# Splitting the softmax probabilities on GpSimd, and building the layer-1 weights column by column

## The diff under test

GpSimd takes over the whole split, with one operation more (the normalised probabilities are written to a tile of their own); VectorE keeps masking, maximum and reciprocal. Of the weights, rows 0 to 31 stay row by row on VectorE; rows 32 to 95 and 96 to 159 are two blocks of 64 column instructions on VectorE, of which the second is spread over steps up to 7; rows 160 to 255 are 64 columns on GpSimd, 42 ahead of the first split and 8 more ahead of each later one. TensorE waits for whole blocks. The junk tile has 3 buffers in place of 4.

```diff
-WE_ROWS = 88
-WE_EARLY, WE_START = 32, 60
+WE_EARLY, WE_SECOND, WE_ROWS = 32, 96, 160
+SLICES_BEFORE = 42
-JUNK = 4
+JUNK = 3
-SOFTMAX_OPS = [[[0], [1], []], [[2], [3], [4]], [[5, 6], [], []]]
+SOFTMAX_OPS = [[[0], [1], []], [[2], [], []], [[], [], []]]
...
+            def split_parts(n):
+                b = n % 2
+                pool.wait_ge(rinv_ready, n + 1)
+                if n >= 1:
+                    pool.wait_ge(parts_ready, n)
+                nc.gpsimd.tensor_scalar(high[:, :], pr[:, b, :], rinv[:, b:b + 1], par[:, NOT0_AT:NOT0_AT + 1],
+                                        ALU.mult, ALU.mult).then_inc(split, 1)
+                nc.gpsimd.tensor_scalar(norm[:, :], pr[:, b, :], rinv[:, b:b + 1], 1.0,
+                                        ALU.mult, ALU.mult).then_inc(split, 1)
+                pool.wait_ge(split, 4 * n + 2)
+                nc.gpsimd.tensor_tensor(rest[:, :], norm[:, :], high[:, :], ALU.add).then_inc(split, 1)
+                pool.wait_ge(split, 4 * n + 3)
+                nc.gpsimd.tensor_scalar(middle[:, :], rest[:, :], par[:, IS2_AT:IS2_AT + 1], 1.0,
+                                        ALU.mult, ALU.mult).then_inc(split, 1)
+                pool.wait_ge(split, 4 * n + 4)
+                if n >= 2:
+
+                    pool.wait_ge(bc_done, 2 * QUADS * (n - 1))
+                nc.gpsimd.tensor_tensor(parts[:, b, :], rest[:, :], middle[:, :], ALU.add).then_inc(parts_ready, 1)
...
+            done = 0
+            for place in range(2 * LAST_STEP):
+                for n in range(NCH):
+                    if place == 2 * l3_step(n) + 1:
+
+                        upto = min(H, SLICES_BEFORE + 8 * n)
+                        for h in range(done, upto):
+                            weights(h)
+                        done = upto
+                        split_parts(n)
+                for k in helped_at(place // 2, place % 2):
+                    products(k)
...
-                if 4 * k < WE_ROWS:
+                if 4 * k < WE_EARLY:
                     pe.wait_ge(we_rows, k + 1)
+                elif 4 * k == WE_EARLY:
+                    pe.wait_ge(we_block, 1)
+                elif 4 * k == WE_SECOND:
+                    pe.wait_ge(we_block, 2)
                 elif 4 * k == WE_ROWS:
                     pe.wait_ge(we_slice, 1)
...
+            def columns(r0, r1, h0, h1):
+                for h in range(h0, h1):
+                    ins = nc.vector.tensor_scalar(we[:, r0:r1, h], q_t[:, r0:r1], w4[:, h:h + 1], w_key[:, h:h + 1],
+                                                  ALU.mult, ALU.add)
+                if h1 == H:
+                    ins.then_inc(we_block, 1)
...
-            for k in range(WE_EARLY // 4, WE_START // 4):
-                weights(k)
+            columns(WE_EARLY, WE_SECOND, 0, H)
             convert_mask(0, 2)
-
-            later = {3: [(weights, 15), (weights, 16)], 4: [(weights, 17), (weights, 18)],
-                     5: [(convert_mask, 2, 5), (weights, 19)], 6: [(weights, 20), (weights, 21)],
+            columns(WE_SECOND, WE_ROWS, 0, 16)
+
+            later = {3: [(columns, WE_SECOND, WE_ROWS, 16, 28)], 4: [(columns, WE_SECOND, WE_ROWS, 28, 40)],
+                     5: [(convert_mask, 2, 5)], 6: [(columns, WE_SECOND, WE_ROWS, 40, 52)],
+                     7: [(columns, WE_SECOND, WE_ROWS, 52, H)],
                      9: [(convert_mask, 5, 9)], 13: [(convert_mask, 9, NCH)]}
```

More of the change, by code:

```diff
@@ L166, in build_program @@
         high = sb("high", [P, S], BF16)
+        norm = sb("norm", [P, S])
         rest = sb("rest", [P, S])
@@ L199, in build_program @@
         we_rows = sem("we_rows")
+        we_block = sem("we_block")
         we_slice = sem("we_slice")
@@ L209, in build_program @@
         exp_done = sem("exp_done")
+        rinv_ready = sem("rinv_ready")
         split = sem("split")
@@ L257, in _, with weights, products @@
             pool.wait_ge(w1_ready, 2)
-            for h in range(H):
+            def weights(h):
                 ins = nc.gpsimd.tensor_scalar(we[:, WE_ROWS:, h], q_t[:, WE_ROWS:], w4[:, h:h + 1], w_key[:, h:h + 1],
                                               ALU.mult, ALU.add)
-            ins.then_inc(we_slice, 1)
-            for x, k in enumerate(HELPED):
-                n = UNITS[k][0]
+                if h == H - 1:
+                    ins.then_inc(we_slice, 1)
+            def split_parts(n):
[16 more added lines that the diff above has]
+                nc.gpsimd.tensor_tensor(parts[:, b, :], rest[:, :], middle[:, :], ALU.add).then_inc(parts_ready, 1)
+            def products(k):
+                x, n = HELPED.index(k), UNITS[k][0]
                 pool.wait_ge(help_copied, x + 1)
@@ L318, in exps @@
                 act.wait_ge(max_ready, n + 1)
+                if n >= 2:
+                    act.wait_ge(parts_ready, n - 1)
                 nc.scalar.activation(pr[:, n % 2, :], sc[:, n % 2, :], ACT.Exp, bias=nmax[:, n % 2:n % 2 + 1],
@@ L479, in weights @@
                     ins = nc.vector.scalar_tensor_tensor(out=we[:, r, :], in0=w4, scalar=q_t[:, r:r + 1],
-                                                         in1=w_key_ps if 4 * k < WE_EARLY else w_key[:, :],
+                                                         in1=w_key_ps,
                                                          op0=ALU.mult, op1=ALU.add)
                 ins.then_inc(we_rows, 1)
+            def columns(r0, r1, h0, h1):
[4 more added lines that the diff above has]
+                    ins.then_inc(we_block, 1)
             for k in range(WE_EARLY // 4):
@@ L520, in softmax @@
                     nc.vector.tensor_reduce(nmax[:, b:b + 1], sc[:, b, :], AX.X, ALU.max, negate=True).then_inc(max_ready, 1)
-                elif op == 2:
+                else:
                     dve.wait_ge(exp_done, n + 1)
[L523 to L537, removed]
+                    nc.vector.reciprocal(rinv[:, b:b + 1], rsum[:, b:b + 1]).then_inc(rinv_ready, 1)
             def sum_rows(k):
```

## What the kernel has to compute

```python
q = jnp.broadcast_to(query[:, None, :], keys.shape)          # 2048 x 200 x 128
att_input = jnp.concatenate([q, keys, q - keys, q * keys], axis=-1)
h1 = jax.nn.relu(jnp.einsum('bsk,kh->bsh', att_input, W1) + b1)   # 512 -> 64
h2 = jax.nn.relu(jnp.einsum('bsh,hg->bsg', h1, W2) + b2)          # 64 -> 64
scores = (jnp.einsum('bsg,go->bso', h2, W3) + b3)[..., 0]
scores = jnp.where(mask == 0, NEG_INF, scores)
weights = jax.nn.softmax(scores, axis=-1)
output = jnp.einsum('bs,bsd->bd', weights, keys)
```

## Where the time went without the edit

| | |
|---|---|
| time, median of 3 runs | 157.64 us (157.48 to 158.49) |
| profiled execution, span | 156.3 us (cores: 151.5 to 156.3) |
| busy: PE, DVE, ACT, POOL | 124.4, 133.0, 102.4, 48.3 us |
| DVE `sum_rows` L550, 238 of 128x200 | 73.2 us |
| DVE split: high L526, rest L530, middle L534, parts L537, 16 each | 6.7, 6.8, 5.6, 6.2 us |
| DVE weights L479, 32 rows early, 56 rows later | 6.2, 14.6 us |
| POOL weight columns L259, 64 of 128x168 | 36.0 us |

### Its profile

How to read it: one execution, slowest core, us unless ns; L and a number is a source line. 1 busy time by engine, 2 the same in 40 slices (tenths; PEclk the granted TensorE clock), 3 DMA queues, 4 the chain that set the end, 5 groups by cost and what they waited for, 6 DMA issues and landing times.

```text
span 156.3 us, 5052 instructions; the slowest of 8 cores (151.5 to 156.3 us)
## 1 busy us (share of the span) xinstructions
PE 124.4 (80%) x1291; PEld 59.9 (38%) x1291; DVE 133.0 (85%) x696; ACT 102.4 (65%) x277; POOL 48.3 (31%) x86
## 2 busy tenths in 40 slices
PE   5657494897599997989698989898898989878250
PEld 1234143353334453535353534444454535333010
DVE  1999935979988599999989898889889898988793
ACT  0455544669154785868586959495959586864894
POOL 7999999999500000000000000000000000003593
PEclk9999958699655999999999999999999999997555
DMA  4999989999997291656565747392830000000000
GB/s 114 218 311 343 138 174 423 300 303 325 331 333 279 59 321 62 193 228 216 209 210 214 252 173 264 157 324 101 288 154 2 4 2 0 4 0 2 4 2 17
DMA packets 3723, 27.58 MB, mean 176 GB/s; under 512 B 576, under 2 KB 832, under 8 KB 1984
## 3 DMA queue, kind: packets, MB, share of 16 engines
q1 hardware_dynamic: 3552, 27.22, 54.2%
q10 hardware_dynamic: 144, 0.04, 0.1%
HBM read 27.13 MB, written 0.13 MB: 174 GB/s over the span
## 4 chain that ended last, share of the span: by engine, by line
DVE 33%; issue 21%; PE 16%; DMA 12%; ACT 6%; SPq 4%; DVEq 3%; POOL 2%; ACTq 1%; POOLq 0%
DVE junk L550 18%; DMA ring<-keys 12%; PE ps L396 6%; PE ps L408 4%; DVE sc L517 3%; DVE rest L530 3%; PE ps_b L430 3%; DVE middle L534 3%; DVE high L526 3%; DVE nmax L520 2%; POOL h L273 2%; ACT pr L319 2%; SPq L226 2%; PE ps_b L445 2%; DVEq L549 2%
## 5 line engine op out<-in xcount | busy, mean ns | idle before, releaser
L550 DVE SCALAR_TENSOR_TENSOR junk<-ring,ps_b 128x200 f32<-128x200 f32 x238 | 73.2, 357 | 3.3 <-PE ps_b L445 1.6
L396 PE MATMUL ps<-ring,we 128*64 128x200 f32 x512 | 57.8, 359 | 8.4 <-DMA ring<-keys 4.8
L295 ACT ACTIVATE h<-ps,bias 128x200 f32<-128x200 f32 x128 | 46.4, 429 | 16.6 <-PE ps L396 16.0
L396 PEld LDWEIGHTS ps<-ring,we 128*64 128x64 f32 x512 | 34.9, 143 | 27.2 <-issue 22.9
L273 POOL TENSOR_TENSOR h<-h,ring 128x200 f32<-128x200 f32 x14 | 8.5, 633 | 104.3 <-ACT h L328 104.3
L259 POOL TENSOR_SCALAR we<-par,w_key 128x168 f32<-128x168 f32 x64 | 36.0, 667 | 0.3 <-DVE w_key L474 0.3
L305 ACT ACTIVATE h<-ps,par 128x400 f32<-128x400 f32 x64 | 34.4, 590 | 2.5 <-PE ps L408 2.3
L408 PE MATMUL ps<-h,par 64*64 64x400 f32 x256 | 31.9, 553 | 0.2 <-ACT h L305 0.2
L445 PE MATMUL ps_b<-parts,sel 32*128 32x200 bf16 x246 | 23.4, 263 | 4.1 <-DVE junk L550 3.9
L430 PE MATMUL ps_b<-h,w_sb 128*32 128x200 f32 x240 | 14.6, 364 | 11.3 <-DVE junk L550 10.8
L445 PEld LDWEIGHTS ps_b<-parts,sel 32*128 32x128 bf16 x246 | 7.5, 94 | 32.5 <-issue 32.5
(11 more groups left out here) (35 smaller groups left out, 52.8 us busy)
## 6 DMA issues: line engine op xcount, KB each, us to landing
ring<-keys SPq DMA_DIRECT2D x13, 1600.0 KB, 8.1
ring<-keys SPq DMA_DIRECT2D x4, 800.0 KB, 16.2
ring<-keys SPq DMA_DIRECT2D x4, 400.0 KB, 6.7
mask_sb<-mask SPq DMA_DIRECT2D x4, 150.0 KB
par<-params SPq DMA_DIRECT2D x1, 256.0 KB, 2.8
out<-out_t SPq DMA_DIRECT2D x2, 64.0 KB, 4.9
par<-params ACTq DMA_DIRECT2D x1, 37.0 KB, 3.0
```

The lines of the kernel that those rows point to most:

```text
L295: ins = nc.scalar.activation(h1[:, t % 2, j, u * S:(u + 1) * S], ps_1[k % 2][:, u * S:(u + 1) * S], ACT.Relu, bias=bias1[:, 2 * k + u:2 * ...
L396: mm = pe.matmul(ps_1[k % 2][half * H:(half + 1) * H, u * S:(u + 1) * S], we[:, r, :], ring[:, n % RING, i * S:(i + 1) * S], start=True, s ...
L550: nc.vector.scalar_tensor_tensor(out=junk[:, m % JUNK, :], in0=ring[:, n % RING, i * S:(i + 1) * S], scalar=1.0, in1=bank[:, j * S:(j + 1) ...
```

## Expected

VectorE was taken to set the pace at 7.47 us per chunk, with TensorE close behind and the limit after the change. 157.6 less 5.5 for the chunks plus 2 for the start gave 154.1; predicted 154.0 us, range 149.5 to 158.5.

## Timing with the edit

Change in run time: +5.4%.

The changed kernel takes 166.34 us (median of 5 runs, 164.01 to 166.88) against 157.64 us: a ratio of 1.054 (95% interval 1.048 to 1.061). It is slower by about 5%.

What follows compares the result with a forecast made beforehand.

Steps and rivals of the forecast that it cites:

- a net loss of 2 us for the start: Start of the kernel: first chunk's probabilities 2 to 4 us later, part of it coming back; 2 us added to the sum.
- the first block of 64 columns: Weights of rows 32 to 95, unusable by TensorE before the last column; expected near 28 us, keys awaited until 25.92 now.
- What was to bring some of it back: At the start: GpSimd done with its 42 columns by about 22 us, regaining part of the 2 to 4 us.
- The gain per chunk: Between about 50 and 138 us: 0.5 us in each of some 11 chunks, 5.5 us in all.
- VectorE sets the pace and TensorE takes over: Middle chunks: VectorE falls to some 5.6 us per chunk; TensorE limits at 6.76, in practice about 6.95 us.
- The split on GpSimd: Each chunk: five operations, about 3.2 us, hidden because the broadcasts come over 2 us after the parts are ready.
- some 3.0: Each chunk: the time in us given for the split on VectorE now, against about 3.2 us on GpSimd.
- The prediction's way to a slower kernel: Start: engines take turns through the columns, first block near 35 us, 9 us never made up: 161 us; slower 0.17.

## Looking back

### Why the prediction was wrong

**Main cause.** The change made the kernel 5.4% slower because VectorE's weights behind row 31 took 32.7 us in 128 instructions instead of 14.6 us in 56, all of it between 13 and 58 us, where VectorE's order already sets when ScalarE and TensorE go on. The new weights alone, with the split left on VectorE, took 166.43 us, as slow as the whole change (166.34). The split alone on GpSimd, with the weights as before, took 154.93 us, 1.8% faster than before. With the whole change but the same 128 rows in one block of 64 instructions, all ahead of the first softmax, VectorE's weights took 17.1 us and the kernel 155.70.

**The step that failed: a net loss of 2 us for the start.** The prediction's sum held 2 us for the first block of 64 columns, expected "near 28 us", and for the first chunk's probabilities, expected 2 to 4 us later than before; part of that was to come back. For the block it was right: TensorE went on at 28.7 us. But VectorE went on with 64 more columns, 16 ahead of the first softmax and 48 between the next chunks (6.8, 3.4 and 3.7 us at 34, 47 and 54 us), and no term of the sum held them. So the probabilities of the first chunk were ready 7.3 us later (their parts at 37.5 instead of 30.2 us). The bill that was missing is one subtraction: 18.1 us more of weights (32.7 less 14.6) against about 6 us of splits saved in the four chunks that fall into that time (4 times 1.58, from 25.3 us of splits in 16 chunks before). The lag was 7.2 us at the scores of chunk 1 (the moment ScalarE copies them) and 9.0 us at those of chunk 4. What was to bring some of it back, that GpSimd is done early with its first 42 columns, had no effect: it was done at 24.4 us and then idled 9.7 us for VectorE's softmax.

**Most of the loss arises between the chunks.** Set the change beside the kernel with the one block. Up to the first softmax they are nearly alike: it starts at 32.19 and 30.97 us, ScalarE's first exponential waits for it 9.61 and 8.86 us, and TensorE waits 5.28 and 7.95 us for its block. At the scores of chunk 1 the change is 1.8 us behind (39.52 against 37.72), at those of chunk 3 7.4 us (59.62 against 52.21), at those of chunk 4 10.7 us (70.21 against 59.47). Between chunks 1 and 3 VectorE works off what is left of the 48 columns (13.9 us in all); the other kernel has none there. That kernel was 5.4 us later than the kernel before at chunk 1 and 1.7 us earlier at chunk 4. So there a late first softmax was made up for, with no weights in VectorE's order afterwards.

**How the time of VectorE reaches the others.** Every engine works in a fixed order. The first softmax stood behind 80 columns until 32.19 us; ScalarE's exponential sat idle for it for 9.61 us, the second layer's relu stood behind the exponential, and TensorE waited 2.66 us for that relu, besides 5.28 us for the block. Between the chunks it goes on in the same way: behind the 12 columns at 47.01 us stand VectorE's maximum, for which ScalarE's exponential waits, and the sums that free the PSUM banks, for which TensorE's broadcast waits (in brackets: the wait, and who ended it):

```profile
48.86 1.57 PE L439 MATMUL ps<-ring,we 128*64 128x200 f32 x16
52.21 0.35 PE L488 MATMUL ps_b<-parts,sel 32*128 32x200 bf16 x4 [1.78 <-DVE junk L587]
...
51.65 0.46 ACT L358 ACTIVATE pr<-sc,nmax 128x200 f32<-128x200 f32 x1 [3.19 <-DVE nmax L571]
```

**On some cores TensorE's clock adds to it.** After the 5.28 us of idle time 16 matmuls took 2.93 us, where the same 16 took 1.57 us at 15 us; on the slowest core the granted clock over 32 to 60 us is 0.74, a mix of 2.4 and 1.2 GHz, against 0.94 in the kernel with the one block. The clock was back at 1.00 from 40 to 52 us and fell again behind the wait of 1.78 us above (0.66 from 52 to 56 us). The chain of waits of the changed kernel shows most of a chunk at the lower level (L529 are VectorE's columns; of TensorE, L439, L451 and L473 are layers 1, 2 and 3, L488 the broadcast):

```profile
55.69 1.60 DVE we L529 x6
...
57.88 1.56 PE ps_b L473 x16
59.44 1.53 PE ps L439 x8
60.98 0.44 PE ps_b L488 x4
61.42 1.54 PE ps L451 x8
62.96 0.45 PE ps_b L488 x4
63.41 2.87 PE ps L439 x16
...
83.80 0.92 PE ps_b L473 x16
```

Layer 3 takes 1.56 us at 57.88, right behind VectorE's last columns, and 0.92 us at 83.80. From the scores of chunk 3 to those of chunk 4 it took 10.6 us on this core, and 7.4 us on core 1 of the same execution, which had the upper level (busy of PE, PEld, DVE, ACT, POOL; clock; DMA; first the slowest core, then core 1):

```profile
59.62:70.21 10.59, 10.20 (x84) 4.55 (x84) 6.18 (x36) 6.01 (x15) 2.83 (x5) 0.65 0.43 155
```

```profile
58.63:66.00 7.37, 7.01 (x84) 3.59 (x82) 6.40 (x40) 5.68 (x15) 2.75 (x5) 1.00 0.62 226
```

So the clock cost the slowest core about 3 us in this chunk. It isn't the main cause: from chunk 1 to chunk 3 core 1 took 19.7 us and the slowest core 20.1, against 14.5 us in the kernel with the one block.

**The gain per chunk was half of what was forecast.** The prediction let a chunk come every 6.95 us instead of 7.47 once TensorE is the limit, 5.5 us over eleven chunks. That VectorE sets the pace and TensorE takes over was right: VectorE's share fell from 18.42 to 15.58 of 20 us. But the new pace is 7.3 us. TensorE is busy 57.14 of the 60 us from 80 to 140 us, 7.0 us per chunk and not the 6.76 taken over from before, and about once per chunk it idles near 0.36 us because layer 3 needs a relu that ScalarE hasn't done (waits of TensorE from 80 to 140 us: us in total, times, longest):

```profile
PE ps_b L473 <- ACT h L341: 2.5, 7, 0.4
```

So ten chunks win 2.4 us (2.8 with the split alone on GpSimd), not 5.5 over eleven. By the same 0.24 us, eleven would win 2.6.

**The split on GpSimd stayed hidden, but for the end.** The prediction gave it about 3.2 us per chunk, in time for the broadcasts. It takes 3.0 us (153.63 to 156.63 in the last chunk). On VectorE it had taken 2.2 us (87.75 to 89.93), not the "some 3.0" set against it, which changes nothing in the sum. Until the last chunk no broadcast waited for it; there TensorE waits 3.5 us, once, and GpSimd's last ten products start behind the split, 5.6 us after the last scores instead of 3.4. From the last scores to the end it takes 13.9 us in every kernel with the split on GpSimd and 12.0 us in both without. These 1.9 us were in no term.

**The prediction's way to a slower kernel had the right sign for the wrong reason.** It supposed that VectorE and GpSimd take turns all through the columns, so that the first block comes near 35 us and the kernel takes 161. VectorE's columns took 0.242 us each while GpSimd worked through its own (37 in 8.97 us from 13.32) and 0.232 us with GpSimd idle (16 in 3.71 us from 28.60): in the first block next to no turns were taken. The 48 later ones, with GpSimd at work on splits and columns, did get slower: 13.9 us, against 11.3 us in the kernel with the weights alone, where GpSimd had nothing to do by then.

**Why the split off VectorE bought nothing beside the new weights.** The weights alone and the whole change reach chunk 4 at the same time (70.28 and 70.21 us), though the change has the split off VectorE. At chunk 3 the change was 1.7 us ahead (59.62 against 61.34): about 4.7 us for three splits less, an estimate from 1.58 us each, and 2.6 us lost on slower columns. The slowest core then lost this lead in the chunk at the lower clock (10.6 against 8.9 us).

**What stays open.** The kernel with 64 instructions of 128 rows changes two things at once, VectorE's time and the place of the columns, since none are left between the chunks. The scores tell where the 10.7 us between the two kernels arise; how they divide between shorter work and better place wasn't tried, as no kernel had 128 small instructions all ahead of the first softmax. What in GpSimd's work slowed VectorE's later columns wasn't separated either.

### What to carry to other kernels

When work moves between engines, add up for each engine what it has to do in each stage, not over the whole span: here VectorE was busy 5.4 us less in all and 7 us more in the one stage where the rest waits for it. Count all the instructions of the new form, those that come later too, with the time of one read at its own size, and look for what stands behind them in the engine's order: work between the chunks held up every chunk, while work ahead of the first was made up for later. Splitting many small instructions by rows or by columns is the same bill; making each one larger is what cut it (17.1 us instead of 30.1 to 32.7).

### What the runs showed of the hardware that was not expected

A VectorE column instruction hardly depends on its length here: 0.235 us each for 64 rows (54 in 12.67 us) and 0.266 us for 128 rows (64 in 17.05 us). An estimate from these two: about 0.20 us per instruction and 0.5 ns per row. The row form, without columns, costs about the same, 0.229 us (64 in 14.63 us). All three were taken ahead of the first softmax; later, beside GpSimd's splits and columns, the 64-row column took 0.28 to 0.31 us (24 in 6.80, 12 in 3.68 us), against 0.234 us with GpSimd idle (12 in 2.81 us, weights alone).

The Trainium skill says, in "VectorE: DVE Perf Modes", section "The TRN2 errata", that the extra cost of operands from SBUF is paid per instruction, so that one large tile pays it once and many small ones each time; the two sizes here agree (twice the rows for 13% more). The Trainium skill also has, in "Vector Engine (DVE) Microarchitecture Reference", section "5.2 Measured stream behaviour on trn2", about 75 ns per instruction plus 1.04 ns per column, found with instructions of 1024 columns and more. That would give estimates of 142 and 208 ns for 64 and 128 rows; the measurements are 235 and 266 ns, and they decide.

On GpSimd the column of 96 rows took 0.44 us (38 in 16.78 us from 5.74), and one of 168 rows 0.58 us in the kernel before (48 in 27.64 us from 13.42): there, too, fewer rows save less than in proportion.
